# Closing the last counted level of expert tiles inside a group, ten-slot group spacing, and two banks for the spread rows

## What was changed

The fifth counted level is closed after five of group 4's seven token tiles, by a count of its own in bank 7, so that it ends at expert tile 59; the last level takes 46 tiles, and its places are worked out from four running counts in place of three wherever the later groups are laid out. Groups 4, 5 and 6 begin at slots 23, 33 and 43 in place of 24, 35 and 46. In the first stage the rows that are subtracted from the first weights are spread into bank 7 for experts 1, 3 and 5 and into bank 3 for the others, and group 0's squares and ranks, which use bank 7, wait for the last of these.

```diff
+PART = 5
-BASES = {3: 13, 4: 24, 5: 35, 6: 46}
+BASES = {3: 13, 4: 23, 5: 33, 6: 43}
-              6: ((53, 1, 1), (54, 2, 1), (55, 1, 0), (56, 0, 1), (57, 1, 1), (58, 1, 0), (60, 1, 0))}
+              6: ((50, 1, 1), (51, 2, 1), (52, 1, 0), (53, 0, 1), (54, 1, 1), (55, 1, 0), (57, 1, 0))}
-FIRST_RANKS = {1: (8, 9), 2: (12, 18), 6: (56, 59)}
+FIRST_RANKS = {1: (8, 9), 2: (12, 18), 6: (53, 56)}
+SPREAD_7 = (1, 3, 5)
-    READY = [2 * START[g + 1] - (E - 1) for g in FULL]
     FROM = FULL[-1]
-    CEILS = GROUPS - FROM
+    PARTED = START[FROM] + PART
+    COUNTED = [START[g + 1] for g in FULL[:-1]] + [PARTED]
+    READY = [2 * k - (E - 1) for k in COUNTED]
+    CEILS = GROUPS - FROM + 1
+    def row(g):
+        return g if g <= FROM else g + 1
     def complete(k):
-        return min(TILES, 2 * START[max(FROM, GROUP[k]) + 1] + E - 1)
+        return min(TILES, 2 * (PARTED if k < PARTED else START[GROUP[k] + 1]) + E - 1)
...
+        def spread_bank(e):
+            return bank[7] if e in SPREAD_7 else bank[RING]
+        part_bank = bank[7][:, GT * E + E:GT * E + 2 * E]
...
             def load_tile(j):
-                    until = START[FULL[lev] + 1] if lev < NF else NT
-                    for k in range(START[FULL[lev - 1] + 1] if lev else 0, until):
+                    for k in range(COUNTED[lev - 1] if lev else 0, COUNTED[lev] if lev < NF else NT):
...
             def square(g):
+                if g == 0:
+                    act.wait_ge(s_less, SPREAD_7[-1] + 1)
...
             def less_row(e):
-                dve.tensor_tensor(rows, rows, bank[RING][:, :].unsqueeze(1).to_broadcast([P, KC, HID]), ALU.subtract
+                dve.tensor_tensor(rows, rows, spread_bank(e)[:, :].unsqueeze(1).to_broadcast([P, KC, HID]), ALU.subtract
...
             def back(g):
-                t.did(dve.tensor_tensor(filled[:, g + 1, :], count_bank, filled[:, g, :], ALU.add))
+                if g == FROM:
+                    t.did(dve.tensor_tensor(filled[:, FROM + 1, :], part_bank, filled[:, g, :], ALU.add))
+                t.did(dve.tensor_tensor(filled[:, row(g + 1), :], count_bank, filled[:, row(g), :], ALU.add))
...
             def ranks(g):
+                if g == 0:
+                    pe.wait_ge(s_less, SPREAD_7[-1] + 1)
+                if g == FROM:
+                    for i in range(PART):
+                        pe.matmul(part_bank, ones[:, :], both16[:, i, :], start=i == 0, stop=i == PART - 1)
...
             def broadcast_row(e):
-                if e:
-                    pe.wait_ge(s_less, e)
-                pe.matmul(bank[RING][:, :], pair[:, e:e + 1].to_broadcast([P, P]), br[:, 0:HID], start=True,
+                if e == 1:
+                    pe.wait_ge(s_mcat, 1 + 4 * KC)
+                if e > 1:
+                    pe.wait_ge(s_less, e if (e in SPREAD_7) == (e - 1 in SPREAD_7) else e - 1)
+                pe.matmul(spread_bank(e)[:, :], pair[:, e:e + 1].to_broadcast([P, P]), br[:, 0:HID], start=True,
```

More of the change, by code:

```diff
@@ L115, in gnn_moe @@
     assert DUMMIES <= GT and WIDTH == HC * D and CAP % P == 0 and P == 2 * DH and KC == 2 and H == 4 and E == 8
-    READY = [2 * START[g + 1] - (E - 1) for g in FULL]
     FROM = FULL[-1]
-    CEILS = GROUPS - FROM
+    PARTED = START[FROM] + PART
+    COUNTED = [START[g + 1] for g in FULL[:-1]] + [PARTED]
+    READY = [2 * k - (E - 1) for k in COUNTED]
+    CEILS = GROUPS - FROM + 1
+    assert FULL == tuple(range(FROM + 1)) and 0 < PART < SIZES[FROM]
+    def row(g):
+        return g if g <= FROM else g + 1
     NF = len(FULL)
@@ L225, in gnn_moe @@
         posi = sb("posi", [P, NT, TOP], I32)
-        filled = sb("filled", [P, GROUPS + 1, E])
+        filled = sb("filled", [P, GROUPS + 2, E])
         filled_i = sb("filled_i", [1, E], I32)
@@ L331, in gnn_moe @@
         count_bank = bank[7][:, GT * E:GT * E + E]
+        part_bank = bank[7][:, GT * E + E:GT * E + 2 * E]
         oh_bank = bank[7][:, 512 - P:512]
         square_bank = bank[7][:, P - 32:P - 32 + D]
-        assert GT * E + E <= P - 32
+        assert GT * E + 2 * E <= P - 32
         def seven_rows(dram, g):
@@ L961, in last_tiles @@
                 A = slice(0, CEILS * E)
-                t.did(dve.tensor_scalar(tdown[:, A], filled[:, FROM + 1:GROUPS + 1, :].rearrange("p l e -> p (l e)"),
+                t.did(dve.tensor_scalar(tdown[:, A], filled[:, FROM + 1:GROUPS + 2, :].rearrange("p l e -> p (l e)"),
                                         1.0 / P, (P / 2 - 0.5) / P, ALU.mult, ALU.add))
@@ L1124, in back @@
                 t.did(dve.tensor_tensor(rank[:, N, :], rank_bank[:, 0:m * E].rearrange("p (t e) -> p t e", e=E),
-                                        filled[:, g, :].unsqueeze(1).to_broadcast([P, m, E]), ALU.add))
-                t.did(dve.tensor_tensor(filled[:, g + 1, :], count_bank, filled[:, g, :], ALU.add))
+                                        filled[:, row(g), :].unsqueeze(1).to_broadcast([P, m, E]), ALU.add))
+                if g == FROM:
+                    t.did(dve.tensor_tensor(filled[:, FROM + 1, :], part_bank, filled[:, g, :], ALU.add))
+                t.did(dve.tensor_tensor(filled[:, row(g + 1), :], count_bank, filled[:, row(g), :], ALU.add))
                 t.wait()
@@ L1141, in back @@
                 if g == LAST:
-                    dve.tensor_copy(filled_i[:, :], filled[0:1, GROUPS, :]).then_inc(s_fill, 1)
+                    dve.tensor_copy(filled_i[:, :], filled[0:1, GROUPS + 1, :]).then_inc(s_fill, 1)
                     t.wait()
```

## The computation

```python
xn = layernorm(x)
xt = (xn @ weight).reshape(-1, 4, 64)
alpha = softmax(leaky_relu(einsum(xt[src], attn_l) + einsum(xt[dst], attn_r)), axis=1)
x = x + broadcast(einsum('nh,nhd->nd', alpha[:n], xt[dst[:n]]), over 4 heads)
xf = layernorm(x)
probs = softmax(xf @ gate_w + gate_b)
top2_vals, top2_idx = top_k(probs, 2)
cw = zeros(n, 8).at[n, top2_idx].add(top2_vals)
for e in range(8):                       # W1 256x512, W2 512x256
    out += cw[:, e] * (gelu(xf @ W1[e] + b1[e]) @ W2[e] + b2[e])
x = x + out
```

## Baseline

| | |
|---|---|
| median of 3 runs | 631.19 us (631.03 to 632.58) |
| the profiled execution | 632.16 us, span 630.4 us |
| PE busy | 485.6 us (77%) |
| DVE / ACT / POOL busy | 362.8 / 304.6 / 311.6 us |
| POOL scatters (L605) / combine gathers (L619) | 103.9 us / 100.5 us, 98 each |

### Profiler output for the unedited kernel

The page is one execution under the profiler, slowest core; times in us unless marked ns, Lnnn a source line. Parts: engine busy times, 40 slices in busy tenths (PEclk is TensorE's granted clock), DMA queues, the critical chain, the costliest instruction groups (busy, mean ns, idle before and its releaser), DMA issues.

```text
span 630.4 us, 13185 instructions
## 1 busy us (share of the span) xinstructions
PE 485.6 (77%) x3084; PEld 422.0 (67%) x3084; DVE 362.8 (58%) x1186; ACT 304.6 (48%) x680; POOL 311.6 (49%) x352
## 2 busy tenths in 40 slices
PE   5696899388220899989989999999999999993000
PEld 4564666268120688978979989899999999993000
DVE  1687559025682485784686757553444477775332
ACT  2473885245332666756658666644444444440000
POOL 6500008477247777476475621600000677777773
PEclk9797999879665799997999999999999999998555
DMA  7929697673416547456366452532224589988762
GB/s 259 356 84 299 203 281 217 213 241 89 147 50 213 154 159 246 131 179 205 118 198 195 147 177 89 195 122 69 85 68 127 150 254 281 272 262 271 207 199 86
DMA packets 84886, 114.97 MB, mean 182 GB/s; under 512 B 12940, under 2 KB 72788, under 8 KB 84688
## 3 DMA queue, kind: packets, MB, share of 16 engines
q1 hardware_dynamic: 49136, 54.98, 28.0%
q0 software_dynamic: 13440, 34.36, 18.4%
q10 hardware_dynamic: 22240, 24.80, 11.6%
HBM read 64.70 MB, written 49.47 MB: 181 GB/s over the span
## 4 chain that ended last, share of the span: by engine, by line
PE 53%; issue 12%; DVE 11%; POOL 9%; DMA 5%; ACT 5%; ACTq 2%; SPq 1%; POOLq 0%; DVEq 0%
PE bank L1418 6%; PE bank L1450 6%; PE bank L1443 6%; PE bank L1419 6%; PE bank L1442 6%; PE bank L1422 6%; PE bank L1431 6%; PE bank L1330 5%; PE bank L1292 4%; POOL dispatched_rows L605 4%; POOL gx L619 3%; DMA xr<-x,edge 2%; DVE gx L1043 2%; DMA xin<-dispatched_rows 1%; DVE gx L1064 1%
## 5 line engine op out<-in xcount | busy, mean ns | idle before, releaser
L619 POOL DMA_INDIRECT gx<-expert_rows,posi x98 | 100.5, 1026 | 112.3 <-DMA expert_rows<-yb 90.0
L605 POOL DMA_INDIRECT dispatched_rows<-gx,posi x98 | 103.9, 1060 | 92.6 <-DVE posi L1137 36.3
L1228 DVE TENSOR_TENSOR xTlo<-bank,xThi 128x256 fp32r<-128x256 f32 x105 | 44.4, 423 | 129.9 <-ACT xThi L749 128.1
L1442 PE MATMUL bank<-w2hi,hThi 128*128 x420 | 106.2, 285 | 0.2 <-ACT yb L764 0.2
L1443 PE MATMUL bank<-w2lo,hThi 128*128 x420 | 105.5, 284 | 0.0
L1418 PE MATMUL bank<-w1hi,xThi 128*128 x210 | 95.0, 452 | 2.2 <-issue 1.3
L758 ACT ACTIVATE hb<-bank 128x512 f32<-128x512 f32 x105 | 62.9, 599 | 57.3 <-PE bank L1422 56.3
L749 ACT ACTIVATE xThi<-bank 128x256 fp32r<-128x256 f32 x105 | 40.3, 384 | 102.8 <-PE bank L1292 102.0
L1419 PE MATMUL bank<-w1lo,xThi 128*128 x210 | 85.4, 406 | 0.0
L1442 PEld LDWEIGHTS bank<-w2hi,hThi 128*128 128x128 f32 x420 | 80.6, 192 | 4.9 <-issue 0.6
L1443 PEld LDWEIGHTS bank<-w2lo,hThi 128*128 128x128 f32 x420 | 80.6, 192 | 4.5
(11 more groups left out here) (206 smaller groups left out, 782.7 us busy)
## 6 DMA issues: line engine op xcount, KB each, us to landing
xin<-dispatched_rows SPq DMA_DIRECT2D x105, 128.0 KB
expert_rows<-yb ACTq DMA_DIRECT2D x105, 128.0 KB
xa<-x SPq DMA_DIRECT2D x7, 896.0 KB, 7.5
gnn_rows<-gx ACTq DMA_DIRECT2D x7, 896.0 KB, 5.1
xr<-gnn_rows SPq DMA_DIRECT2D x49, 128.0 KB, 3.3
out<-xr SPq DMA_DIRECT2D x49, 128.0 KB, 3.2
xr<-x ACTq DMA_DIRECT2D x5, 896.0 KB, 7.2
transformed_rows<-xt SPq DMA_DIRECT2D x7, 604.0 KB, 5.2
```

The source lines that it names most:

```text
L605: pool.indirect_dma_start(xs, bass.IndirectOffsetOnAxis(posi[:, k, i:i + 1], 0), gx[:, SLOT[k], 0:D], None, bounds_check=XS_ROWS - 1, oob_ ...
L619: pool.indirect_dma_start(gx[:, c + i * GT, 0:D].bitcast(I32), None, ys, bass.IndirectOffsetOnAxis(posi[:, k, i:i + 1], 0), bounds_check=X ...
L1442: pe.matmul(o, lhs, weights(w2hi, at, c * D, D), start=c == 0, stop=False)
```

## Measured

New time over old: 0.9862, so faster.

The changed kernel took 623.79 us (median of 4 runs, 621.68 to 624.38) against 631.11 us for the kernel before beside it: a ratio of 0.9862, 95% interval 0.9836 to 0.9889. The medians differ by 7.3 us; by the ratio it would be 8.7. Forecast were 617.5 us, 13.6 us faster, with a range of 611 to 624 us. The profiled execution took 624.38 us, with a span of 622.7 us.

The account below looks back on a forecast made before the run. The end was taken as set by the first closing gather's start plus GpSimd's own pace. From 631.2 us, minus 13.9 (early close), plus 1.5 (spacing), minus 1 (second bank) gave 617.8, said as 617.5 us, range 611 to 624.

Parts of the forecast that it names:

- The early close of the fifth counted level: Before the closing gathers: first gather needs tiles 0 to 72, not 76; 13.9 us earlier, all reaching the end.
- The tail: Closing 98 gathers: GpSimd's own pace, 1.33 us apart, never waiting for data; end about 10 us after the last.
- The last level's slack: Last level opening at tile 59: four slots earlier, last group only three; some 5 us spare, one slot takes 3.5.
- The cost of ten slots per group: Later groups' spacing: group 6 may be late for VectorE by 2 or 3 us; charged 1.5 us.
- GpSimd's idle 6.68 us: GpSimd before group 5: idle time read as slack, of which a slot less per group takes about 4 us.
- GpSimd's round: Last groups: some 36 us of issues against ten slots may hold VectorE back; four stalls give about 634 us; slower 0.07.
- The second bank: First stage: removes TensorE's 5.2 us wait, but ScalarE's bias_row waits for the same subtraction; counted 1 us gain.

## Looking back

### Why the prediction was right in direction and in its main mechanism, and gave nearly twice the gain

**The main cause of the outcome.** GpSimd's closing run of gathers starts when the expert tiles that the first token tiles need are stored. The early close of the fifth counted level makes that four tiles fewer, 4 x 3.48 = 13.9 us, and 5.9 us of it are given back on the way there, since TensorE comes to tile 72, the last that is needed, 6.7 us later than the kernel before did (456.54 against 449.84 us; the store then landed some 0.8 us sooner): the run starts at 482.86 us instead of 490.89, 8.0 us earlier, and lasts 129.35 us as before (129.10). The median fell by 7.3 us, where 13.6 were forecast. It was in part luck that the time still fell into the range of 611 to 624 us: the median of 623.79 lies 0.2 us inside its end, and two of the four executions (624.37 and 624.38) lie outside.

**The tail: right.** The prediction said that the closing gathers are bound by GpSimd's own pace and that no later token tile would have to wait for the last experts. So it was: after the first gather GpSimd idles only some 0.30 us in front of each, and the end follows the last gather's start by 10.4 us, as before.

**The last level's slack: right.** The expert tiles that wait for the last group's rows now begin at tile 59, four slots earlier, while that group begins only three slots earlier. The prediction counted about 5 us of slack for the rows and took off 3.5. The time from the last scatter to the transpose of the first such tile fell from 11.33 us (407.19 to 418.52) to 8.02 us (403.19 to 411.21), by 3.3, and tile 59 did not wait. TensorE's lateness did not make this room: in the run with TensorE's turn a slot later and half of the last gathers left out (612.2 us, told below) tile 59 came at 400.81 us, 10.4 us sooner, and the time was 8.03 us. The slack depends on the groups coming closer: with the early close kept and the groups put back to every 11 slots, tile 59 waited 7.64 us and the kernel took 626.1 us. So the spacing earns its place, by some 2 us: it is needed to use the early close, and it is also what takes back nearly half of it.

**The cost of ten slots per group: the mis-sized term.** The prediction charged 1.5 us, because GpSimd might bring the last group's gathers to VectorE 2 or 3 us late. It measured 7.4 us in the profile: tiles 20 to 57 take 152.16 us, not 144.76. The ten-slot spacing put alone into the kernel before made it slower by a factor of 1.0106, 6.7 us (9.0 by the medians). The wait was the wrong one, too. In the changed kernel VectorE waited only 0.6 us for gathers between 250 and 420 us, and GpSimd's idle time before group 5 was 7.43 us, no less than the 6.68 before. The wait that grew was TensorE's, for a table that VectorE makes, and the sum had no term for it. At its two places half of the 7.4 us was lost (four tiles there took 26.96 us, 23.26 before); the other half is spread over the remaining 33 tiles, and what causes it was not tried. The reasoning took a group's work as a number of slots, so that a slot less per group would bring groups 4 and 5 one and two slots earlier. But they came as they did before. The positions of groups 3 to 5 were ready at 261.1, 305.5 and 349.0 us in the changed kernel, and in the kernel before at

```profile
259.60 0.17 DVE L1137 CAST posi<-posf 128x14 int32<-128x14 f32 x1
...
305.53 0.18 DVE L1137 CAST posi<-posf 128x14 int32<-128x14 f32 x1
...
348.46 0.17 DVE L1137 CAST posi<-posf 128x14 int32<-128x14 f32 x1
```

A group took some 44 us (42.9 to 45.9 in the two kernels), whether TensorE ran ten or eleven tiles in it; where it runs ten, the tile is lost.

**What holds the 44 us.** Two limits that nearly coincide, which is why the slack read from GpSimd's idle 6.68 us misled.
- The one-hot turn. Seventeen slots into a group TensorE transposes a table that VectorE has just made, and the expert tile that stands behind this in its program begins only then (330.71 and 330.98 us in the changed kernel). VectorE's steps stand behind ScalarE's copies, and those behind the seven squares of the next group, which the tighter spacing moves into the slots just ahead of this turn: before, three of the seven had begun when TensorE went on there (at 283.89 and at 330.10 us), in the changed kernel all seven (286.28 and 330.71 us). The waits there grew from 4.5 to 7.2 us in all, and after the second of them TensorE's granted clock was 0.50 where it had stayed at 1.00: a tile of 5.87 us in place of 4.05.
- GpSimd's round: a group's 14 scatters, then the 14 gathers of the group after next, which may use the same buffers only then, then the landing, then the first steps of that group on VectorE. The prediction named this one as what would make the kernel slower.

Either one alone gives way to the other. With TensorE's turn issued a slot later its waits vanished, but VectorE then waited 8.2 us for the gathers, and the kernel took 624.5 us. With half the gathers of the last two groups left out the turn still waited 7.2 us: 622.3 us. With both, the group period fell to 39.4 us and the kernel took 612.2 us, though only by leaving out work that the result needs. That the two combine this way is shown; that the squares are what delays the table is read from the timelines, not tried by moving the squares.

For a round like GpSimd's the record of one gather is not its whole length. The Trainium skill, in "Perfetto Trace Analysis", section "DMA Instruction — SWDGE (GPSIMD)", says that the profiler ends such an instruction when its descriptors are written, not when the data has moved. The trace agrees: the last gather's record is 0.99 us long, and the chain of waits follows its data for 2.76 us.

**The second bank: right in mechanism, nothing in the time.** The prediction said that the 5.2 us for which TensorE waited for the single bank would come back behind ScalarE, which waits for the same subtraction, and counted 1 us. It did: ScalarE waited 3.4 us for it and TensorE's longest wait for ScalarE's turned tiles rose from 1.2 to 3.7 us. The first expert tile starts 0.8 us earlier, tile 20 0.35 us. With one bank put back the kernel took 623.0 us, the same within its interval; the 1 us can't be seen in the time.

### What to carry to other kernels

When work is squeezed into fewer slots, ask what its length is in time: if a chain of engines takes 44 us, ten slots will last as long as eleven did. Follow the whole round, buffer to buffer, and list every in-order wait that would catch the engine next, because slack read from one limit says nothing of a second that lies beside it. Two limits that nearly coincide show themselves only when both are lifted in one run.

### What the runs showed of the hardware that was not expected

The cost of a short wait of TensorE depended on more than its length. At the one-hot turn of group 4 a wait of 2.42 us left the granted clock at 1.00 in the kernel before, and the tile that began behind it took 4.05 us. At the turn of group 3 a shorter wait, of 2.05 us, was followed by 0.50 (1.2 GHz of 2.4) from 285 to 291 us, and that tile took 6.93 us. With the early close and the groups 11 slots apart, waits of 2.10 and 2.31 us at the same two turns were each followed by 0.50, with tiles of 5.19 and 5.23 us. The waits of 3.52 and 3.65 us in the changed kernel were followed by 0.50 as well, with tiles of 5.88 and 5.87 us. What tells the first case from the others was not tried.
